# A decoder kernel: context loaded in two pieces, masks as 64-row products, and two smaller moves

**Profile.** How to read it: one execution, slowest core, us unless ns; L and a number is a source line. 1 busy time by engine, 2 the same in 40 slices (tenths; PEclk the granted TensorE clock), 3 DMA queues, 4 the chain that set the end, 5 groups by cost and what they waited for, 6 DMA issues and landing times. The chain is left out here.

```text
span 323.4 us, 9058 instructions; the slowest of 8 cores (318.8 to 323.4 us)
## 1 busy us (share of the span) xinstructions
PE 282.8 (87%) x3009; PEld 136.0 (42%) x3009; DVE 219.1 (68%) x449; ACT 213.5 (66%) x363; POOL 85.7 (26%) x157
## 2 busy tenths in 40 slices
PE   7488998799799999899899899989998788988884
PEld 3136776446333333333343233324535345544343
DVE  0285983669998798788668996898224989237322
ACT  1067835664568968887786878977884464653744
POOL 5003967158701030010122261234000114014100
PEclk9989999999999999999999999999999999999999
DMA  6997331242322221000000000000000000000001
GB/s 134 289 309 251 107 96 58 104 154 105 137 77 106 108 104 61 1 2 2 2 0 3 4 0 2 2 3 3 0 2 2 1 2 1 2 0 4 2 1 34
DMA packets 6813, 18.40 MB, mean 57 GB/s; under 512 B 928, under 2 KB 3056, under 8 KB 6768
## 3 DMA queue, kind: packets, MB, share of 16 engines
q1 hardware_dynamic: 6272, 17.65, 16.4%
q10 hardware_dynamic: 496, 0.16, 0.3%
HBM read 15.91 MB, written 1.90 MB: 55 GB/s over the span
## 5 line engine op out<-in xcount | busy, mean ns | idle before, releaser
L1239 DVE TENSOR_REDUCE mpart<-slot 128x2 f32<-128x802 f32 x128 | 122.0, 989 | 18.6 <-PE slot L1004 16.8
L1188 ACT ACTIVATE pT<-slot 128x1024 f32<-128x1024 f32 (+1 forms) x78 | 78.0, 1022 | 14.8 <-PE slot L1016 14.2
L1004 PE MATMUL slot<-Kst,Qu 64*128 64x401 f16 x256 | 43.6, 336 | 7.7 <-ACT pT L1188 4.0
L1033 PE MATMUL acc<-pT,v 128*9 128x256 f32 (+1 forms) x624 | 47.9, 381 | 0.0
L1016 PE MATMUL slot<-Qs,Kst 64*128 64x256 bf16 (+1 forms) x416 | 40.9, 273 | 2.5 <-DVE mpart L1239 1.4
L1004 PEld LDWEIGHTS slot<-Kst,Qu 64*128 64x128 bf16 x256 | 14.0, 93 | 38.5 <-issue 36.4
L1188 ACT ACTIVATE kU<-slot 128x1024 f32<-128x1024 f32 (+1 forms) x26 | 26.6, 1023 | 3.2 <-PE slot L1016 3.0
L1016 PEld LDWEIGHTS slot<-Qs,Kst 64*128 64x128 f16 (+1 forms) x416 | 14.6, 95 | 29.4 <-issue 26.6
L1914 DVE TENSOR_REDUCE c_nmax<-lring 128x2 f32<-128x256 f32 (+1 forms) x32 | 15.8, 546 | 5.4 <-PE lring L1589 5.4
L168 POOL TENSOR_TENSOR kn<-kU,krs 128x512 f32<-128x512 f32 (+1 forms) x8 | 8.3, 1039 | 35.8 <-DVE tscale L496 23.1
L1794 ACT ACTIVATE Kst<-lring 128x256 f32<-128x256 f32 (+1 forms) x32 | 13.8, 488 | 5.6 <-PE lring L1589 5.6
(11 more groups left out here) (382 smaller groups left out, 497.5 us busy)
## 6 DMA issues: line engine op xcount, KB each, us to landing
Kst<-kscr SPq DMA_DIRECT2D x32, 200.1 KB
xnat<-in_x_rows_dram SPq DMA_DIRECT2D x4, 512.0 KB, 13.1
xcols<-in_x_cols_dram SPq DMA_DIRECT2D x4, 512.0 KB, 15.8
ctxT<-in_ctx_cols_dram SPq DMA_DIRECT2D x2, 800.5 KB, 8.0
kscr<-khl SPq DMA_DIRECT2D x4, 400.2 KB
wt<-in_weights_dram SPq DMA_DIRECT2D x1, 576.0 KB, 9.4
cm<-in_const_mats_dram SPq DMA_DIRECT2D x1, 512.0 KB, 15.2
wp<-in_wp_dram SPq DMA_DIRECT2D x2, 256.0 KB, 5.4
```

The lines of the kernel that those rows point to most:

```text
L1004: ins = mm(slot("PAIR", n)[:, o, 0:UCOL], Qu[b][64 * o:64 * o + 64, 2 * q + i, P * half:P * half + P], keys.Kst[b][64 * o:64 * o + 64, 2 * ...
L1033: ins = mm(acc[32 * i:32 * i + HD + 1, 0:L], keys.v9[b][0:r, kt, 4 * q + i, :], pT[s % PBUF][0:r, i % 2, L * (i // 2):L * (i // 2) + L], s ...
L1188: activation(pT[s % PBUF][0:r, :, :], slot("SCORES", s)[0:r, :, :], ACT.Exp).then_inc(exp_done, 1)
L1239: v.tensor_reduce(mpart[gr % 2][:, half, 2 * i:2 * i + 2, c], slot("PAIR", n)[:, :, 0:UCOL], AX.X, ALU.max)\
```

**Starting point.**

| what | value |
|---|---|
| time, median of 3 runs | 327.44 us (326.61 to 328.96) |
| profiled execution's own time | 325.02 us |
| its span, slowest core | 323.4 us |
| PE (matmul) busy | 282.8 us, 87% |
| DVE busy | 219.1 us, 68% |
| ACT busy | 213.5 us, 66% |
| POOL busy | 85.7 us, 26% |
| L1579, masks | 12.2 us, x64, 272 ns each |
| DMA | 18.40 MB |

**Task.**

```python
# layer 0
x = x + toeplitz_attention(x)            # rms norm, causal convolution over the 16 rows, gates
k = layernorm(ctx @ Wk); v = ctx @ Wv    # 1601 keys of 16 heads, 8 wide
x = x + softmax(layernorm(xn @ Wq) * sqrt(8) @ k.T) @ v @ Wp + bp   # cross-attention
x = x + fp4_linear(silu(gate) * up, w_down)    # weights and activations quantised by blocks
# layer 1
x = x + recurrence(xn)                   # h = lam * h + (1 - lam) * x
x = x + causal_attention(q from xn, k and v from the context's first 256 tokens)   # mask: keys up to the query
x = x + tanh_ffn(xn)
```

**Modification.** Four parts. The context's first 512 columns are loaded by themselves, ahead of the first rows of x, and the first key product waits for these alone. The block that set the six epsilons ahead of all other work is gone; VectorE sets them at the start of the first stage, and ScalarE waits for them at the roots. The three items that transpose the quantised weights go from steps 65, 66 and 67 of the cross-attention to 14, 15 and 21. The causal masks are no longer one 128-row product (a copy of the mask matrix times the identity) for each bank, but two 64-row products per bank, one for each half of the rows: a selection matrix picks rows of a 64x64 triangle. They are loaded ready made (a 128x512 table of 16-bit values) late, and two of the 12 constant matrices and GpSimd's copies go. Four warming products are added.

```diff
-NCM = 12
+NCM = 10
+MHEAD = 192
+MCOLS = 2 * MHEAD + P
...
-        pe.wait_ge(self.g.ctx_in[n // 4], 16)
+        pe.wait_ge(self.g.ctx_first if n == 0 else self.g.ctx_in[n // 4], 16)
...
+                sp.dma_start(g.ctxT[0][:, 0:KCH], a["ctx_cols"][0][:, 0:KCH]).then_inc(g.ctx_first, 16)
                 rows_of_x(0)
-                sp.dma_start(g.ctxT[0][:, :], a["ctx_cols"][0]).then_inc(g.ctx_in[0], 16)
+                sp.dma_start(g.ctxT[0][:, KCH:S], a["ctx_cols"][0][:, KCH:S]).then_inc(g.ctx_in[0], 16)
...
                     if n == ROOTS:
+                        act.wait_ge(warmed, 1 + len(EPSILONS))
                         act.wait_ge(small, 3)
...
                 v.memset(g.identb[:, :], 1.0).then_inc(warmed, 1)
+                for n, value in enumerate(EPSILONS):
+                    v.memset(g.eps[:, n:n + 1], value).then_inc(warmed, 1)
...
+WEIGHT_AT = (14, 15, 21)
...
     for j, item in enumerate(weight_items()):
-        add(5 * KT + j, *item)
+        add(WEIGHT_AT[j], *item)
...
+                sp.dma_start(g.masks[:, :], g.late_from["const_masks"]).then_inc(g.late_in, 16)
...
-                late.masks_pool(pool)
...
-LATE_WARM = {("CSHIFT", (0, 0)): 8, ("CEXP", (0, 1, 2)): 2, ("CSHIFT", (0, 2)): 4, ("GATE", (1, 0)): 4, ("HQT", (1, 0)): 3, ("RIN", 1): 2,
+LATE_WARM = {("CSHIFT", (0, 0)): 9, ("CEXP", (0, 1, 2)): 3, ("CSHIFT", (0, 2)): 6, ("GATE", (1, 0)): 4, ("HQT", (1, 0)): 3, ("RIN", 1): 2,
...
-        def start_with_mask(o, mask, w, diagonal):
-
-
-            part = out[o][:, 0:2 * w].rearrange("p (i c) -> p i c", i=2)[:, :, diagonal:diagonal + P]
-            mm(part, identb, self.masks[:, mask, :].unsqueeze(1).broadcast_to([P, 2, P]), start=True, stop=False,
-               skip_group_check=True)
+        def start_with_masks(mask, w, diagonal):
+
+
+            masks = g.masks[:, :].bitcast(BF16)
+            for r in range(2):
+                picks = MHEAD * mask + 64 * (1 - r)
+                edge = 2 * MHEAD + 64 * mask
+                for o in range(2):
+                    rows = slice(64 * o, 64 * o + 64)
+                    part = out[o][:, 0:2 * w].rearrange("p (i c) -> p i c", i=2)[:, :, diagonal + 64 * r:diagonal + 64 * r + 64]
+                    mm(part, masks[rows, picks:picks + P], masks[rows, edge:edge + 64].unsqueeze(1).broadcast_to([64, 2, 64]),
+                       start=(r == 0), stop=False, skip_group_check=True)
...
-        with nc.Block() as block:
-            @block.vector
-            def _(dve):
-                for n, v in enumerate((LN_EPS, 1e-18, 1e-8, 1.0, LN_EPS ** 2, HD * LN_EPS)):
-                    nc.vector.memset(g.eps[:, n:n + 1], v)
```

More of the change, by code:

```diff
@@ L11 @@
 I32 = mybir.dt.int32
+U16 = mybir.dt.uint16
 ALU = mybir.AluOpType
@@ L39 @@
 LN_EPS = 1e-5
-(C_CENTER, C_BCENTER, C_HEL, C_VAR7, C_ID, C_MEAN, C_BMEAN, C_HELS, C_IND7S, C_DEN, C_CAUS, C_CAUST) = range(12)
+(C_CENTER, C_BCENTER, C_HEL, C_VAR7, C_ID, C_MEAN, C_BMEAN, C_HELS, C_IND7S, C_DEN) = range(10)
 C_REST = C_ID
-NCM = 12
+NCM = 10
+MHEAD = 192
+MCOLS = 2 * MHEAD + P
+EPSILONS = (LN_EPS, 1e-18, 1e-8, 1.0, LN_EPS ** 2, HD * LN_EPS)
 V_EPSK, V_IND7, V_DELTA = 0, 1, 2
@@ L67, in constants @@
         den[32 * i + 8, 32 * i:32 * i + 32] = 1.0
-    caus = np.where(np.arange(P)[None, :] <= np.arange(P)[:, None], 0.0, -1e30)
+    c, j, half = np.arange(64)[:, None], np.arange(MHEAD)[None, :], np.arange(64)[None, :]
+    masks = np.concatenate([(c == j - 63) | ((c == 0) & (j < 63)), (c == j - 65) | ((c == 63) & (j > 128)),
+                            np.where(c <= half, -1e30, 0.0), np.where(c >= half, -1e30, 0.0)], axis=1).astype(np.float32)
+    masks = np.concatenate([masks, masks], axis=0)
     root = np.sqrt(float(HD))
-    m_ = np.stack([ident - mean, ident - blk, helb, var7b, ident, mean, blk, helb * root, ind7b * root, den,
-                   caus, caus.T], axis=1).astype(np.float32)
+    m_ = np.stack([ident - mean, ident - blk, helb, var7b, ident, mean, blk, helb * root, ind7b * root, den], axis=1).astype(np.float32)
     v = np.zeros((P, NCV), np.float32)
@@ L83, in constants @@
     return {"const_mats": np.ascontiguousarray(m_.reshape(P, NCM * P)), "const_cols": v,
-            "const_toep": toep.reshape(ROWS, B * P)}
+            "const_toep": toep.reshape(ROWS, B * P),
+            "const_masks": (masks.view(np.uint32) >> 16).astype(np.uint16)}
 (WV, _, WQ, WK0, WVAL0, WU, _, WO, _, BW, CW, K1, V1, Q1, O1, F1, F2, F3) = range(18)
@@ L1089, in small @@
                             if q == 0:
-                                pe.wait_ge(g.late_in, 48)
+                                pe.wait_ge(g.late_in, 64)
                             ins = mm(out[:, 0:L], g.wp[:, q, :], accS[:, q, :], start=(q == 0), stop=(q == 3), skip_group_check=True)
@@ L1449, in __init__ @@
             sem(n) for n in ("squared", "centred", "n_log", "n_rs", "lams", "h_in", "scanned", "r_added"))
-        self.masks, self.masks_in = sb("masks", [P, 2, P], BF16), sem("masks_in")
         self.freed = {"WEIGHT": self.w_in, "XTOK": self.x_tok, "XQT": self.xq_in, "GATE": self.gate_in, "UP": self.gated,
@@ L1521, in decay_dve @@
         v.tensor_tensor_scan(self.hb[:, :], self.decay[:, :], self.hin[0][:, :], 0.0, ALU.mult, ALU.add).then_inc(self.lams, 1)
[L1523 to L1527, removed]
     def slots_pool(self, pool):
@@ L1670, in pe @@
             q, j = rest
-            pe.wait_ge(self.masks_in, 2)
-            for o in range(2):
-                start_with_mask(o, BY_QUERY, *((P, 0) if j == 0 else (L, P)))
+            start_with_masks(BY_QUERY, *((P, 0) if j == 0 else (L, P)))
             pe.wait_ge(*((self.q_in_a, at["QSTACKA", n]) if q < 2 else (self.q_in_b, at["QSTACKB", n])))
@@ L1684, in pe @@
             first = P * (1 - j // 2)
-            for o in range(2):
-                start_with_mask(o, BY_KEY, L - first, 0)
+            start_with_masks(BY_KEY, L - first, 0)
             pe.wait_ge(self.shifted, at["CSHIFT", (n, q)])
@@ L2061, in program @@
         g.late_in, g.late_from = g.sem("late_in"), a
-        g.brow = sb("brow", [P, P])
+        g.brow, g.masks = sb("brow", [P, P]), sb("masks", [P, MCOLS], U16)
         g.bias, g.eps = sb("bias", [P, 9]), sb("eps", [P, 6])
@@ L2066, in program @@
         g.ctxT = [sb(f"ctxT{b}", [P, S]) for b in range(B)]
-        g.ctx_in = [g.sem(f"ctx_in{b}") for b in range(B)]
+        g.ctx_in, g.ctx_first = [g.sem(f"ctx_in{b}") for b in range(B)], g.sem("ctx_first")
         g.kscr = nc.dram_tensor("kscr", (B, 2, 2, HD, NPAIR, S), F16, kind="Internal").ap()
-        with nc.Block() as block:
-            @block.vector
-            def _(dve):
-                for n, v in enumerate((LN_EPS, 1e-18, 1e-8, 1.0, LN_EPS ** 2, HD * LN_EPS)):
-                    nc.vector.memset(g.eps[:, n:n + 1], v)
         order = late_order()
```

**Effect.** New time over old: 0.9867, so faster.

The changed kernel takes 321.48 us (median of 4 runs, 320.72 to 322.27) against 327.28 us before in the same set (4 runs, 326.61 to 328.96). The ratio is 0.9867, 95% interval 0.9826 to 0.9909: 1.3% faster. The profiled executions differ by less than the medians: 321.95 against 325.02 us, slowest spans 320.4 against 323.4 us. The profiled execution of the kernel before, at 325.02 us, is faster than each of its four timed runs, so its trace shows the low end of that kernel.

A forecast was written before the change was run, and what follows sets the result against it. The prediction took the front to be bound by the scale's wait for ScalarE and the end by mask hand-overs: 2.3 + 0.4 + 1.7 + 0.3 = 4.7 us, so 327.4 becomes 322.7 us, between 318.8 and 326.2 us.

The forecast's parts named there:

- The first step: Front: with 512 context columns loaded ahead, the scale's 3.13 us wait for ScalarE shrinks to about 1 us; 2.3 us gained.
- the dropped block: Kernel start: dropping the constants' block, whose memsets stand at 1.14 us ahead of the first loads, gives 0.4 us.
- The transposes: Cross-attention: the weights' transposes leave the crowded middle, 0.3 us gained.
- The masks' mechanism: Causal end: four 64-row masks hand over after 0.11 instead of 0.31 us, 32 pairs; 1.7 us counted of 4.5 us.
- The four added warming products: Four more warming products lie mostly in idle time; no term in the sum.
- The opposite case: Mask weight loads exposed, 0.2 us on some 24 pairs, 4.8 us, front's gain lost later: 332 us; chance of slower 0.04.

**Why the prediction held, and which of its steps did not.**

**The outcome.** 322.7 us was forecast (318.8 to 326.2) and 321.48 us measured, from 327.28 us. No single part made it: the context's first columns loaded ahead are worth 0.4 to 1.0 us at the first maximum, the moved transposes 1.0 to 1.15 us in the cross-attention, the 64-row form of the masks 0.4 to 0.5 us and the semaphore waits that fell away with the mask copies up to about as much in the last stage. Along the trace the gain is three nearly equal pieces: 1.02 us up to the first maximum of the cross-attention (64.10 to 63.08 us), 1.06 us from the first to the last maximum (152.15 to 151.09 us), 1.04 us in the last stage (71.93 to 70.89 us), together 3.1 us. The medians differ by 5.8 us and the ratio of 0.9867 is worth 4.4 us; what lies above 3.1 us is in no stretch of the profiled executions, and I can't place it. The sum forecast, 4.7 us, was made of other sizes. It gave too much to the front and to the masks and too little to the transposes, and it is 1.6 us above what the stretches show. That it met the timed difference so closely is in part luck.

**The first step, that the scale of x stops waiting for ScalarE's work on the keys, held; its size and that all of it is kept were the errors.** Forecast were 2.3 us for the wait and 0.4 us for the dropped block. The 2.3 us were read from the slowest core, where the wait fell from 3.13 us to 0.44 us on the slowest core after; the mean of the eight cores fell from 1.74 to 0.60 us, by 1.1 us. The scale still came 2.16 us earlier on average, as the variance ahead of it was ready 1.0 us earlier; with the block back it was ready 0.5 us later again. With the context loaded whole again the scale came 1.4 to 1.8 us later and its mean wait was 2.37 us. But only 1.0 us was left at the first maximum. What was missed is a load that comes later: the value projections need the columns of x, which stand behind the rows in the same stream. Five of eight cores now wait 1.66 to 3.26 us for them. On the three with over 2.4 us, the matrix engine's clock fell to 0.50, the first eight projections took 3.5 to 3.75 us instead of 1.9 us, and ScalarE's Silu, behind the last keys' variance, behind those projections, began 3.5 to 4.2 us after VectorE's first values instead of 1.8 us. A fourth core, whose wait was 1.83 us and whose clock stayed full, had a gap of 2.86 us, so a smaller part of the loss is the late load's own. With seven more warming products ahead of the projections the clock stayed full on all cores and that gap was 1.7 to 2.3 us everywhere, which puts most of that loss down to the clock. The page TensorE: Matmul & The Clock Gate of the Trainium skill, Part 1, says that the clock follows how busy the engine has lately been; the traces agree, with no product between 20 and 22 us and 0.50 of the clock behind it. Even then, the first maximum came only 0.24 us earlier. On six cores a further limit took over: the next stage began 0.66 to 0.80 us after SyncE's eighth issue of the stacked keys' loads, and the matrix engine waited there for 1.13 to 2.57 us instead of 0.94 us. The two others stopped in front of it for 3.05 and 1.96 us, for no reason that the profile shows.

**The transposes were undersized: 0.3 us forecast, 1.0 us measured.** With them moved alone in the kernel before, the stretch from first to last maximum took 150.84 instead of 151.8 us; with them put back in the changed kernel it took 152.24 instead of 151.09 us. The forecast priced them by their own work. Their cost was in the queue: in the steady part the small items share one PSUM bank, a transpose waited 0.93 us for ScalarE to empty it, and the scores behind it in order waited too. The move gains 1.9 us there and pays 1.0 us at the new steps. On the six cores without a loss of their own before, the stretch fell by only 0.7 us, from 151.8 to 151.1 us, as another part of the change took 0.3 us back (see the dropped block).

**The masks' mechanism was right, its size on the path too large: 1.7 us forecast, 1.04 us measured, and half of that isn't the masks' shape.** In the pairs of banks for the exponentials four 64-row products hand over to the scores after 0.12 us instead of 0.31 us in the median, close to the 0.11 us read ahead from the scores' own rows, and scores to the next masks after 0.11 instead of 0.22 us where pairs follow each other; all of these are 64-row products. The forecast took this for all 32 pairs. In the 16 pairs for the maxima, with two semaphore waits between masks and scores, the hand-over took 0.23 us. The page TensorEngine Tiling (Array Packing) of the Trainium skill, Key Properties, says that changing the tiling mode drains the engine; the traces agree: two 128-row mask products follow each other at 0.11 us (0.38 us from first start to last end, 0.27 us one alone), so 0.1 us of the 0.31 us to the scores went at the change to 64 rows, and none of the 0.12 us between two kinds of 64-row products. With 128-row masks but all else changed, the last stage took 71.27 us, so the shape is worth 0.38 us on the path (0.5 us by the 70.7 us of other runs), although 2 us of masks left the chain of waits. The rest left the stage no shorter; the share of the chain in which an engine waited for nothing that the profile shows rose from 16.5% to 18.7%. The other half was for the most part a piece of the change that the forecast did not price at all: the masks arrive by DMA with a wait made long before, so 16 waits for a semaphore fell away. One such wait put back ahead of each of the 16 pairs cost 0.36 to 0.55 us in a single run, though it was always satisfied. A part may be the dropped block's, since with the block back the stage took 71.02 us, 0.1 to 0.3 us more than without it. The four added warming products did nothing (70.7 us without them).

**The opposite case,** mask weight loads exposed at 0.2 us per pair and the front's gain lost, did not come for the masks: the loads of four 64-row masks took no visible time between the products. For the front, about half of it came: 1.0 us of the scale's 2.16 us was left at the first maximum.

**The dropped block** gave its 0.55 us at the first load (issued at 1.05 instead of 1.61 us), and with the block back the scale was 0.69 us later. Whether it reaches the end wasn't shown, since the scatter of the front's instruction waits is larger. The forecast counted it as pure gain, but it also cost: with the block back, the stretch from first to last maximum took 150.83 instead of 151.09 us on average, and the kernel before with only the transposes moved, which has the block too, took 150.84 us. The cause of these 0.3 us stays open.

**What to carry to other kernels.**

When a wait in a stream of loads falls, look at once for the next load that the same engines need, and for what the engine does in the wait: after waits of 2.48 to 3.26 us the matrix engine came back at half clock here, and whatever stood behind it in order paid for that. Price a wait from all cores and not from the slowest alone: here they showed 1.74 and 3.13 us. Price a small item in a full pipeline by the bank that it holds and by what stands behind it in order, not by its own 0.5 us. In a chain of short products, keep neighbours in the same row tiling and drop waits that can never hold; each was worth some tens of nanoseconds to 0.2 us a time here, but only about a fourth of what left the chain of waits of the last stage came out at the end.

**What the runs showed of the hardware beyond that.**

The matrix engine stops at fixed places of its instruction stream. In the front of the changed kernel, on most cores, these are after the 51st of 64 convolution products (0.35 to 0.63 us) and after the 22nd of a later 64 (0.44 to 1.54 us); 123 products with their weight loads lie between, and 124 to the place of the next one. With seven more warming products ahead, the second stop stood seven products earlier. The profile's page has instruction loads of 0.44 MB in 27 packets, 16 KB each. The page Advanced Engine Details and Errata of the Trainium skill, ISA Cache, puts a line at 16 KB, 256 instructions; the spacing of 123 products and 123 weight loads agrees.

Four of the ten kernels profiled (transposes back, waits back, warming products of before, transposes moved alone) stopped at the third such place for 0.75 to 2.9 us on nearly all cores, and their first maximum came 20.2 to 21.3 us after the last Silu on average, against 17.4 to 17.5 us in five others. These five did not stop there, and of the kernel with ten warming products only two cores did, although the instructions up to there are the same in three of the four as in the changed kernel. The whole-kernel times of such variants carry this as up to 3 us that their edit doesn't explain; what decides it stays open. It is the reason that the verdicts above rest on stretches and not on the ratios.
